# Ten tables instead of seven by one-hot products, one array for the features of the whole batch, and pair copies of two tiles at a time

## The edit

Three more tables with 1000 rows (18, 19 and 23) go by one-hot products, so 16 tables are gathered, by four gathers for each tile of 32 samples: 64 in all, where there were 76. Ids and tables of the ten go through a ring of four buffers. The 64 gathers write places of their own and wait for nothing. `feat` has the features of the whole batch, so the products of the selected tables are copied straight to their places, once, and the slots that repeat are copied once a block. The pair copies take two tiles in one instruction (the last two tiles go singly), out of four banks of `ps_gram`, and `pairs` has two buffers. The loops over blocks are written out, in a new order of the work on each engine. The last block's second layer is done as the others' are.

```diff
--- before.py
+++ after.py
-SELECTED = (2, 6, 7, 8, 10, 11, 14)
+
+SELECTED = (2, 6, 7, 8, 10, 11, 14, 18, 19, 23)
 GATHERED = tuple(t for t in range(TABLES) if t not in SELECTED)
 SEL = len(SELECTED)
-EARLY = SEL + 1
+FIRST_GATHERED = 1 + SEL
 SEL_ROWS = 1024
 KSEL = SEL_ROWS // P
 HALF = KSEL // 2
+RING = 4
 WARM_UP = 5
-K_DVE = [KSEL - (1 if i % 3 == 0 else 2) for i in range(SEL)]
+K_DVE = [KSEL - (2 if i % 3 == 2 else 1) for i in range(SEL)]
+
+
+QS = 32
+TILES = P // QS
+NT = BLOCKS * TILES
...
+GROUPS = [(0, 2), (2, 2), (4, 2), (6, 2), (8, 2), (10, 2), (12, 2), (14, 1), (15, 1)]
+BANKS = 4
+GROUP_OF = [n for n, (t, count) in enumerate(GROUPS) for _ in range(count)]
+BLOCK_GROUPS = [GROUP_OF[(c + 1) * TILES - 1] + 1 for c in range(BLOCKS)]
...
-        sel_ids = sb("sel_ids", [P, SEL, BATCH], I32)
-        sel_tbl = [sb(f"sel_tbl{i}", [P, KSEL, D]) for i in range(SEL)]
+        sel_ids = [sb(f"sel_ids{i}", [P, BATCH], I32) for i in range(RING)]
+        sel_tbl = [sb(f"sel_tbl{i}", [P, KSEL, D]) for i in range(RING)]
-        early = sb("early", [P, EARLY, BATCH])
-        first_rows = sb("first_rows", [P, GATHERS, D])
-        rows = sb("rows", [P, GATHERS, D])
-        feat_t = sb("feat_t", [P, P, PAD])
-        pairs = sb("pairs", [P, CHUNKS, P])
+        rows = sb("rows", [P, NT * GATHERS, D])
+        feat = sb("feat", [P, BATCH, PAD])
+        pairs = [sb(f"pairs{i}", [P, CHUNKS, P]) for i in range(2)]
-        ps_gram = [ps(f"ps_gram{i}", [P, 2, 512]) for i in range(2)]
-        ps_sel = [ps_gram[bank // 2][:, bank % 2, :] for bank in sel_bank]
-        ps_l2 = ps_gram[0][:, 0, 0:HID2]
+        ps_gram = ps("ps_gram", [P, BANKS, 512])
+        ps_sel = [ps_gram[:, i, :] for i in range(2)]
+        ps_l2 = ps_l1[1][:, HID2:2 * HID2]
...
+        def group_views(group):
+            t, count = GROUPS[group]
+            c, first = divmod(t, TILES)
+            bank = t % BANKS
+            src = ps_gram[:, bank:bank + count, :].rearrange("p b (n i g) -> p (b n) i g", i=SIDE, g=PAD)
+            samples = slice(first * QS, (first + count) * QS)
+            dst = pairs[c % 2][:, :, samples].rearrange("p k (n j) -> p n j k", j=Q)
             return src, dst
...
+        def feat_out(copy, t, half):
+            g = FIRST_GATHERED + half * HALF_GATHERS * TABLES_PER_DMA
+            count = HALF_GATHERS * TABLES_PER_DMA
+            return copy(feat[:, t * QS:(t + 1) * QS, g:g + count].rearrange("d s f -> d f s"),
+                        ps_tr[half][:, 0:HALF_GATHERS, :].rearrange("d m (f s) -> d (m f) s", s=QS))
...
+                if i >= RING:
+
+                    sp.wait_ge(lo_done, i - RING + 1)
+                    sp.wait_ge(onehot_dve, sum(K_DVE[:i - RING + 1]))
+                    sp.wait_ge(distance_done, i - RING + 1)
+                sp.dma_start(sel_ids[i % RING][:], sel_ids_d[i, :].partition_broadcast(P)).then_inc(sel_ids_in[i], 16)
...
+            for t in range(NT):
+                for m in range(GATHERS):
+                    n = t * GATHERS + m
+                    pool.indirect_dma_start(
+                        out=rows[:, n, :], out_offset=None, in_=tables_d,
+                        in_offset=bass.IndirectOffsetOnAxis(ap=idx[:, n:n + 1], axis=0),
+                    ).then_inc(rows_in[t][m // HALF_GATHERS], 16)
 
...
+            def select(i):
                 if i == 0:
                     pe.wait_ge(first_half_hi, 1)
                 else:
                     pe.wait_ge(hi_done, i + 1)
+                if i >= 2:
+
+                    pe.wait_ge(sel_feat, i - 1)
...
+            def transposes(t):
+                for half in range(2):
+                    pe.wait_ge(rows_in[t][half], 16 * HALF_GATHERS)
+                    if t >= 1:
+
+                        pe.wait_ge(feat_dve if half else feat_act, t)
+                    for m in range(HALF_GATHERS):
+                        n = t * GATHERS + half * HALF_GATHERS + m
+                        last = nc.tensor.transpose(ps_tr[half][:, m, :], rows[:, n, :], ident[:])
+                    last.then_inc(tr_done[half], 1)
+
+            def gram(t):
+                c = t // TILES
+                pe.wait_ge(feat_act, t + 1)
+                pe.wait_ge(feat_dve, t + 1)
+                if t % TILES == 0:
+                    pe.wait_ge(repeats_feat, c + 1)
+                if t == 0:
+                    pe.wait_ge(sel_feat, SEL)
+                if t >= BANKS:
+
+                    pe.wait_ge(pairs_act, GROUP_OF[t - BANKS] + 1)
+                    pe.wait_ge(pairs_dve, GROUP_OF[t - BANKS] + 1)
...
+            def hidden1_dense(c):
+                if c >= 1:
+
+                    pe.wait_ge(hid1_act, c)
+                    pe.wait_ge(hid1_dve, c)
+                    pe.wait_ge(hid2_biased, c)
...
+            def hidden1_pairs(c):
+                pe.wait_ge(pairs_dve, BLOCK_GROUPS[c])
+                pe.wait_ge(pairs_act, BLOCK_GROUPS[c])
...
+            def hidden2(c):
+                pe.wait_ge(hid1_act, c + 1)
+                pe.wait_ge(hid1_dve, c + 1)
...
+            pe.wait_ge(ones_set, 1)
+            for _ in range(WARM_UP):
+                nc.tensor.matmul(ps_tr[1][:, 0:2, :], ones[:, 0:P], ones[:], start=True, stop=True)
+            for i in range(SEL):
+                if i == SEL - 1:
+                    pe.wait_ge(ident_in, 16)
+                    transposes(0)
+                select(i)
+            transposes(1)
+            gram(0)
+            transposes(2)
+            gram(1)
+            hidden1_dense(0)
+            transposes(3)
+            gram(2)
+            gram(3)
+            transposes(4)
+            transposes(5)
+            gram(4)
+            gram(5)
+            hidden1_pairs(0)
+            transposes(6)
+            gram(6)
+            transposes(7)
+            gram(7)
+            hidden2(0)
+            transposes(8)
+            hidden1_dense(1)
+            gram(8)
+            transposes(9)
+            gram(9)
+            hidden1_pairs(1)
+            transposes(10)
+            gram(10)
+            transposes(11)
+            gram(11)
+            hidden2(1)
+            transposes(12)
+            hidden1_dense(2)
+            gram(12)
+            transposes(13)
+            gram(13)
+            hidden1_pairs(2)
+            transposes(14)
+            gram(14)
+            hidden2(2)
+            hidden1_dense(3)
+            transposes(15)
+            gram(15)
+            hidden1_pairs(3)
+            hidden2(3)
...
+            def selected_slot(i):
+                act.wait_ge(sel_psum, i + 1)
+                nc.scalar.copy(feat[:, :, 1 + i], ps_sel[i % 2]).then_inc(sel_feat, 1)
+
+            def dense_slot():
+                act.wait_ge(dense_in, 16)
+                nc.scalar.copy(feat[:, :, 0], dense[:]).then_inc(dense_feat, 1)
+
+            def repeated_slots(c):
+                act.wait_ge(dense_feat, 1)
+                act.wait_ge(sel_feat, REPEATED - 1)
+                nc.scalar.copy(feat[:, bass.ts(c, P), SLOTS:PAD],
+                               feat[:, bass.ts(c, P), 0:REPEATED]).then_inc(repeats_feat, 1)
+
+            def gathered_slots(t):
+                act.wait_ge(tr_done[0], t + 1)
+                feat_out(nc.scalar.copy, t, 0).then_inc(feat_act, 1)
+
+            def interactions(group):
+                t, count = GROUPS[group]
+                act.wait_ge(gram_done, t + count)
+                if t % TILES == 0 and t >= 2 * TILES:
+
+                    act.wait_ge(l1_done, 2 * (t // TILES - 1))
+                tails_out(nc.scalar.copy, group, (0, 1)).then_inc(tails_act, 1)
+                act.wait_ge(tails_act, group + 1)
+                heads_out(nc.scalar.copy, group, (0, 1)).then_inc(pairs_act, 1)
+
+            gathered_slots(0)
             repeated_slots(0)
+            selected_slot(SEL - 1)
+            gathered_slots(1)
+            gathered_slots(2)
+            interactions(0)
+            gathered_slots(3)
             act.wait_ge(b1_in, 16)
+            repeated_slots(1)
+            gathered_slots(4)
+            interactions(1)
+            gathered_slots(5)
+            gathered_slots(6)
+            interactions(2)
+            hidden1(0)
+            gathered_slots(7)
+            repeated_slots(2)
+            gathered_slots(8)
+            interactions(3)
+            gathered_slots(9)
+            gathered_slots(10)
+            interactions(4)
+            hidden1(1)
+            gathered_slots(11)
+            repeated_slots(3)
+            gathered_slots(12)
+            interactions(5)
+            gathered_slots(13)
+            gathered_slots(14)
+            interactions(6)
+            hidden1(2)
+            interactions(7)
+            gathered_slots(15)
+            interactions(8)
+            hidden1(3)
...
+            def interactions(group):
+                t, count = GROUPS[group]
+                dve.wait_ge(gram_done, t + count)
+                if t % TILES == 0 and t >= 2 * TILES:
+
```

(222 more changed lines are left out.)

216 lines of the change are left out of this document (31 added, 185 removed).

## What the kernel has to compute

```python
# ids: (512, 26); tbl_t: (1000 to 125000 rows, 128); r_dense_features: (512, 128)
e = jnp.stack([tbl_0[ids[:, 0]], ..., tbl_25[ids[:, 25]]], axis=1)             # (512, 26, 128)
combined = jnp.concatenate([dense[:, None, :], e], axis=1)                     # (512, 27, 128)
inter = jnp.einsum('bfd,bgd->bfg', combined, combined)[:, _TRIU_I, _TRIU_J]    # (512, 351)
h = jnp.concatenate([dense, inter, dense], axis=1)                             # (512, 607)
h = jnp.maximum(h @ W_top1 + b_top1, 0.0)                                      # (512, 512)
h = jnp.maximum(h @ W_top2 + b_top2, 0.0)                                      # (512, 256)
y = h @ W_top3                                                                 # (512, 1)
```

## The kernel as it stood

| | value |
|---|---|
| time, median of 3 runs | 133.99 us |
| time of the profiled execution | 132.07 us |
| its span in the trace | 130.3 us |
| busy: TensorE / VectorE / ScalarE / GpSimd | 100.0 / 97.2 / 101.6 / 80.5 us |
| chain that ended last: TensorE / VectorE / ScalarE | 47% / 36% / 2% |
| one-hot comparison on VectorE (L586), 45 in all | 18.4 us busy |
| low part of a table on VectorE (L589) | 1213 ns each, 7 in all |
| first layer's bias and maximum on VectorE (L621) | 347 ns each, two a block |
| second layer's bias, maximum and product (L628, L630) | 414 and 426 ns, once a block |
| gathers on GpSimd (L298) | 950 ns (57) and 1357 ns (19) |

### One profiled run, no edit

How to read it: one execution, slowest core, us unless ns; L and a number is a source line. 1 busy time by engine, 2 the same in 40 slices (tenths; PEclk the granted TensorE clock), 3 DMA queues, 4 the chain that set the end, 5 groups by cost and what they waited for, 6 DMA issues and landing times.

```text
span 130.3 us, 2802 instructions
## 1 busy us (share of the span) xinstructions
PE 100.0 (77%) x904; PEld 85.0 (65%) x904; DVE 97.2 (75%) x346; ACT 101.6 (78%) x335; POOL 80.5 (62%) x81
## 2 busy tenths in 40 slices
PE   6789999999975095799429999733989917199990
PEld 5456778888764094797428989533979816178960
DVE  1399999998189999408999973999993799985220
ACT  3159999998989999927999995999999699954100
POOL 1888889888877778777787787777878740000000
PEclk9999999999999757869855599995599999755798
DMA  3999999960212212122122221211212120000000
GB/s 71 257 377 389 389 379 402 388 193 26 60 43 65 60 40 60 49 59 60 40 60 55 53 59 42 60 50 50 60 40 60 40 60 8 0 0 0 5 0 1
DMA packets 6044, 13.40 MB, mean 103 GB/s; under 512 B 1873, under 2 KB 2385, under 8 KB 5905
## 3 DMA queue, kind: packets, MB, share of 16 engines
q1 hardware_dynamic: 3600, 8.28, 18.1%
q0 software_dynamic: 2432, 4.99, 14.0%
HBM read 13.26 MB, written 0.00 MB: 102 GB/s over the span
## 4 chain that ended last, share of the span: by engine, by line
PE 47%; DVE 36%; issue 5%; DMA 5%; ACT 2%; SPq 2%; DVEq 0%
DVE pairs L238 17%; DVE pairs L247 15%; PE ps_l L357 14%; PE ps_gram L412 8%; PE ps_gram L408 8%; PE ps_gram L340 6%; DMA sel_tbl<-in_sel_tbl 5%; PE ps_gram L368 4%; DVE feat_t L280 4%; PE ps_tr L318 3%; PE ps_l L348 2%; PE ps_tr L380 1%; ACT distance L535 1%; PE ps_tr L373 1%; ACT onehot L539 1%
## 5 line engine op out<-in xcount | busy, mean ns | idle before, releaser
L298 POOL DMA_INDIRECT rows<-in_tables,idx x57 | 54.1, 950 | 17.4 <-issue 16.8
L340 PE MATMUL ps_gram<-feat_t 128*64 128x64 f32 x512 | 22.4, 253 | 19.0 <-DVE pairs L247 15.0
L340 PEld LDWEIGHTS ps_gram<-feat_t 128*64 128x64 f32 x512 | 20.1, 164 | 21.8 <-issue 11.8
L238 DVE COPY pairs<-ps_gram 32x32 f32<-32x32 f32 x128 | 27.6, 216 | 3.9 <-PE ps_gram L340 2.1
L238 ACT COPY pairs<-ps_gram 32x32 f32<-32x32 f32 x128 | 26.2, 205 | 5.3 <-PE ps_gram L340 3.8
L298 POOL DMA_INDIRECT first_rows<-in_tables,idx x19 | 25.8, 1357 | 5.8 <-issue 5.5
L247 DVE COPY pairs<-ps_gram 13x32 f32<-13x32 f32 (+1 forms) x128 | 27.5, 215 | 2.0
L247 ACT COPY pairs<-ps_gram 13x32 f32<-13x32 f32 (+1 forms) x128 | 26.4, 206 | 1.6
L586 DVE TENSOR_SCALAR onehot<-sel_ids,row_id 128x512 fp32r<-128x512 int32 x45 | 18.4, 476 | 2.5 <-DMA sel_ids<-in_sel_ids 2.5
L357 PEld LDWEIGHTS ps_l<-pairs,w_pairs 128*128 128x128 f32 x128 | 17.5, 222 | 3.7 <-DVE pairs L247 3.5
L357 PE MATMUL ps_l<-pairs,w_pairs 128*128 128x128 f32 x128 | 18.0, 308 | 2.5 <-DVE pairs L247 2.5
(11 more groups left out here) (36 smaller groups left out, 85.1 us busy)
## 6 DMA issues: line engine op xcount, KB each, us to landing
sel_tbl<-in_sel_tbl SPq DMA_DIRECT2D x6, 512.0 KB, 10.1
sel_ids<-in_sel_ids SPq DMA_DIRECT2D x7, 256.0 KB, 8.8
w_pairs<-in_w_pairs SPq DMA_DIRECT2D x1, 1024.0 KB, 15.1
rows<-in_tables,idx POOLq DMA_INDIRECT x57, 2.5
sel_tbl<-in_sel_tbl SPq DMA_DIRECT2D x2, 256.0 KB, 4.4
w_dense<-in_w_dense SPq DMA_DIRECT2D x1, 512.0 KB, 13.1
w<-in_w SPq DMA_DIRECT2D x1, 512.0 KB, 14.5
first_rows<-in_tables,idx POOLq DMA_INDIRECT x19, 6.2
```

The source lines that it names most:

```text
L238: last = copy(dst[PAD * q:PAD * (q + 1), :, j, :], src[PAD * j:PAD * (j + 1), :, j % SIDE, tails])
L298: pool.indirect_dma_start(out=(rows if c else first_rows)[:, n, :], out_offset=None, in_=tables_d, in_offset=bass.IndirectOffsetOnAxis(ap= ...
L340: last = nc.tensor.matmul(ps_gram[tile % 2][WIDE * side:WIDE * (side + 1), 0, n * WIDE:(n + 1) * WIDE], own, own, start=True, stop=True)
```

## Measured

Slower: a run takes 18.5% more time than it did.

The changed kernel takes 158.01 us, the median of four runs between 157.0 and 160.03, against 134.32 us of the kernel before in the runs beside it: a ratio of 1.185, with a 95% interval of 1.160 to 1.209. (The ratio is of the fast runs alone, those less than 1.5% above the fastest of the same kernel.) The changed kernel is slower by 23.7 us, far more than the 7 us that the prediction named and outside its range.

What follows compares the result with a forecast made beforehand. The prediction had TensorE pace the one-hot stage, then four block loops of 21.5 us as before. The span grows by 13 us for the one-hot stage less 5 behind it, to about 138, and the time to 141 us, range 133 to 149.

Steps and rivals of the forecast that it cites:

- the sum of a block's loop: Blocks behind the one-hot stage: pair groups, row copies, tile products, both layers, transposes and hidden-layer VectorE work make 21.5 us, as now.
- One-hot stage: Start of the kernel: three tables add 11 us, VectorE and ScalarE falling behind add 2 us, ending near 47.5 us.
- Gathers off the path: GpSimd's gathers: they are not on the path to the end, so taking 12 away gives nothing.
- Pair copies: Copies in the blocks: two tiles should take 270 ns; 4.3 us instead of 7, saving 5 to 6 us a block.
- The order gives it back: Blocks: row copies ahead of ready pair groups wait for transposes behind first-layer matmuls, undoing the 5 to 6 us saved.
- the fill and the last block: Behind the one-hot stage: only the shorter fill and last block gain, about 5 us of 95.6.
- The way to the other side: Blocks: TensorE overlaps first layer with pair copies, each loop loses 4 us, time near 127 us; chance of faster 0.12.
- The clock as the cause: Experiments' rival, TensorE: extra time is matmuls at the lower clock after pauses any order leaves; no chance given.

## Review

### Why the prediction was wrong: the direction held, the loss in the blocks was missed

**Main cause.** The changed kernel takes 158.0 us instead of 134.3 because TensorE's list was written in an order in which it and the two copying engines wait for each other. Of the 26.6 us by which the span grew, 11.6 are the longer one-hot stage, which was foreseen, and 15.0 the blocks behind it, which were forecast to get 5 us shorter. With nothing altered but the places of eight calls in TensorE's list (the transposes of six tiles moved ahead of the layers' matmuls, and the dense part of the first layer of two blocks moved behind the next tile's transposes) the same kernel took 130.9 us: 27.1 us less, and about as much as the kernel before, which took 134.1 beside it with runs from 131.3 to 136.2. The three further tables cost 10.5 us (with their products left out it took 147.5). With the list put right, what follows the one-hot stage takes 83.9 us where the kernel before has 95.6, which pays for them. The step of the prediction that failed is the sum of a block's loop, told below.

**One-hot stage: right.** The prediction had 11 us for three tables at TensorE's 3.65 us a table and 2 us for VectorE and ScalarE falling behind, ending near 47.5 us. It ended at 46.33, 11.6 us later than before; with the products of the three tables left out it ended 11.0 us earlier. The 2 us were too many.

**Gathers off the path: right for the changed kernel.** The chain of the changed kernel has no gather in it, so taking away 12 of 76 gave nothing that it shows. It is not so for any order: with TensorE's list put right, the chain runs along GpSimd's gathers for 55% of the span.

**Pair copies: right in size.** 270 ns were forecast for a copy of two tiles, 273 were measured (216 for one tile before). VectorE's busy time behind the one-hot stage fell from 70.1 to 51.8 us.

**The order gives it back: right in kind, and here the sum failed.** The prediction said that a block's loop would be "two pair groups (8.6), four row copies (2.4), two tile products (2.2), the first layer (3.8), the second (2.1), two transposes (0.9) and the hidden layers' VectorE work (1.5): 21.5 us, as now". In the trace block 1, the second of the four, took 27.9 us, from the pair group that starts at 84.02 to that at 111.87. Three terms account for the 6.4 us:

- A wait was left out. The diff has the dense part of the first layer wait for the second layer's bias, which VectorE adds, and so reads out of PSUM, behind a pair group. TensorE stood 5.82 us for it. So the dense part (2.05 us), tile 8's products (1.83) and tile 9's transposes (about 0.4) stand in the chain behind that pair group, where the sum has no term for them: 4.3 us. With nothing but the dense part moved behind the next tile's transposes the kernel took 153.3 us, 4.7 less.
- TensorE's work was priced at its faster clock. Tile 11's products took 1.82 us and the second layer 2.92, for 1.1 and 2.1 in the sum: 1.5 us. In this block the clock granted was 0.82 of full speed on average, and 0.56 while tile 11's products ran, behind a pause of 4.0 us; tile 9's ran at 1.00, behind 4.4 us of work and a pause of 0.7, and took 1.15. The Trainium skill, "TensorE: Matmul & The Clock Gate", Part 1, says that the array runs at 1.2 GHz when it has been idle and at 2.4 when it has been busy. The trace agrees: 1.00 is the upper of these levels, and with the dense part moved alone tile 11's products ran at 0.50, the lower one, behind a pause of 3.99 us, and took 1.97.
- A copy took 0.27 us as forecast, but a group of 16 took 4.55 us with its small gaps, for 4.3: 0.5 us for two.

The first two of these make up most of the rest too. Behind the one-hot stage the changed kernel needed 110.6 us, where the prediction had about 91. Along the whole chain there, the work behind the left-out wait adds up to about 9.5 us in three blocks (dense parts of 2.05, 2.04 and 1.13, products of 1.76 and 1.52, and the transposes), and TensorE's other work to about 8.4 us above the prices of the sum. The largest of these are the last block's first layer, 6.75 us for 3.8, the first block's, 4.96 for 3.8, and its second layer, 3.38 for 2.1. For the 5 us that the fill and the last block were to gain the prediction gave no terms. Moving the dense parts alone, which takes this wait away, gave back 4.7 of the 9.5 us; the rest of this sum is read from the chain, and no run shows it apart.

**The way to the other side.** The prediction named one: that TensorE runs the first layer beside the pair copies after all, 4 us less in each block, 127 us. In the changed kernel it does not. With the transposes of three tiles moved ahead of the first layer's matmuls, and of three ahead of the second layer's, it does, and that alone took the kernel to 140.2 us, 17.8 less. So the prediction named the right lever, but it held that the order loses only what the wider copies win, and the order lost more.

**The clock as the cause: a rival that fell.** Behind the one-hot stage the granted clock was 0.80 in the kernel before and 0.83 in the changed one, and TensorE was busy 67.8 and 67.9 us there: a lower clock does not tell the two apart. Moving the transposes of six tiles alone shortened the stretch behind the one-hot stage from 110.6 to 92.7 us at a granted clock of 0.81, no better than the 0.83 of the changed kernel, and TensorE's busy time there fell by about 4 us only. With the dense parts moved too the clock was 0.91, and TensorE was busy 59.3 us there. That the low clock followed from the waits fits this second step but not the first, where the waits fell and the clock did not rise; it is not shown. How much of the 27.1 us is the clock's alone was not tried apart.

The Trainium skill, "Perfetto Trace Analysis", section "Tensor Engine Instruction (MATMUL, LD_WEIGHTS)", says that TensorE's queue reorders in a limited way, by pulling weight loads ahead of matmuls, and that VectorE and ScalarE take their work strictly in order. The trace agrees: tile 8's products, whose rows were copied by 83.99 us, started at 91.15, behind an instruction that had waited since 83.4.

### What to carry to other kernels

When work is made cheaper on an engine, read the written order of every engine's list around it: each instruction that waits at the head of a list holds all that stands behind it, so what others wait for (here 0.6 us of transposes) belongs ahead of long work (3.8 us of matmuls), and what waits for a late result belongs behind all that is ready. In a forecast, walk the lists of all engines through one whole block with every wait of the diff, those on a reused bank of PSUM too, and price TensorE's work after a pause at the slower clock. Look for idle time ahead of cheap instructions: 45 us in all before 16 row copies of 0.6 us each came from an order, not from a cost.

### What the hardware showed that was not expected

The pauses can cost TensorE more than their own length. The same 32 matmuls of the first layer took 3.77 us in the third block, at a granted clock of 1.00, and 6.75 in the last of the changed kernel, at 0.59, after TensorE had waited 3.7 us for the last pair copies.

GpSimd's gathers, the same 64 in the same list, took 1159 ns on average in the changed kernel, 1395 with the dense part moved and 1289 with both moves, though nothing on GpSimd was altered. The median is 944 ns in all three. The long ones start before 45 us, nearly all of them while the large loads of tables and weights fill the DMA engines (a share of 0.7 to 1.0, and about 0.2 later), and the mean of 1395 holds a single one of 16.8 us. What makes them differ from run to run was not tried.
